# Softmax inverses turned once for two heads and applied to joined features; three more places for up weights

### Which function is being tuned?

```
# x: (1, 2048, 512); 8 heads of 64; 64 experts of width 64, top 6, capacity 256
q, k, v = heads(x @ Wq + bq), heads(x @ Wk + bk), heads(x @ Wv + bv)
weights = softmax(q @ k.T / sqrt(8))          # per head, 2048 x 2048
feats   = weights @ v                         # joined to 2048 x 512
x = layernorm(x + feats @ Wo + bo)
scores = sigmoid(x @ w_gate); top 6 of 64, normalised
y = shared_expert(x) + sum of 6 routed experts(x), each silu(g) * v @ w_down
out = layernorm(x + y)
```

### What was edited?

The inverse of a row sum is written 64 times over by one reciprocal into one half of `row_inv` (128 columns, two heads). Every second pass TensorE turns it with `spread`, for two heads at once. VectorE only empties `pv_acc` at the end of a pass; the joined features of two heads are multiplied by the inverses where they lie in `misc` (`weigh`). ScalarE's copy is gone. The sums and the reciprocal move from step 1 to step 2 of a pass, and ticks of some side jobs move. The ring of up weights has 16 places instead of 13; the three new ones lie over tiles of `base` that are written last, and the loads of pairs 13 to 15 stand behind that of pair 11. `zeros` is now in space that is used only before attention.

```diff
-        row_inv = sb("row_inv", [P, QT], F32, att)
+        row_total = sb("row_total", [P, QT], F32, att)
+        row_inv = sb("row_inv", [P, QT, 2 * D], F32, att)
-        NP, ND = 13, 6
+        NP, ND = 13 + DEFER, 6
+        for d in range(DEFER):
+            unused = base[:, 2 * (SH - 1 + d):2 * (SH + d), :].rearrange("p t n -> p (t n)")
+            up_pairs.append(unused.rearrange("p (g k h) -> p g k h", g=2, k=KC))
 # sync
-            for pair in range(NB // 2, NP - 1):
-                load_up(e, pair)
+            for pair in range(NB // 2, NP):
+                if pair != 12:
+                    load_up(e, pair)
...
+            load_up(e, 12)
 # scalar
-                if 0 <= r < LAST and u == 3:
-                    e.wait_ge(p_spread, m + 1)
-                    if m:
-                        head_out(e, m - 1)
-                    e.activation(scaled[:, :], misc[:, 0:QC], ACT.Copy).then_inc(a_spread, 1)
 # vector
+            def weigh(pair):
+                e.wait_ge(g_join, 2 * pair + 2)
+                e.wait_ge(d_feats, 16 * (pair + 1))
+                e.wait_ge(p_spread, pair + 1)
+                e.tensor_tensor(feats[:, pair % (H // 2), :], feats[:, pair % (H // 2), :], misc[:, 0:QC],
+                                ALU.mult).then_inc(v_feats, 1)
-                    e.wait_ge(a_spread, mv + 1)
-                    e.tensor_tensor(scaled[:, :], pv_acc[:, 0:QC], scaled[:, :], ALU.mult).then_inc(v_scaled, 1)
+                    e.tensor_copy(scaled[:, :], pv_acc[:, 0:QC]).then_inc(v_scaled, 1)
+                if r >= 10 and r % 8 == 3:
+                    weigh(r // 8 - 1)
-                if 0 <= r < LAST and u == 1:
+                if 0 <= r < LAST and u == 2:
                     e.wait_ge(a_exp, 4 * m + 4)
-                    e.reciprocal(row_inv[:, :], row_inv[:, :]).then_inc(v_inv, 1)
+                    if m >= 2:
+                        e.wait_ge(p_spread, m // 2)
+                    e.reciprocal(row_inv[:, :, m % 2 * D:(m % 2 + 1) * D],
+                                 row_total[:, :].unsqueeze(2).to_broadcast([P, QT, D])).then_inc(v_inv, 1)
 # tensor
             def out_project(c, j):
-                head_out(e, c * H + H - 1)
-                head_out(e, c * H + H - 2)
+                e.wait_ge(v_feats, (c + 1) * H // 2)
+            def spread(pair):
+                e.wait_ge(v_inv, 2 * pair + 2)
+                wait_misc()
+                for j in range(QT):
+                    made = e.transpose(misc[:, j * P:(j + 1) * P], row_inv[:, j, :], ident[:, :])
+                made.then_inc(p_spread, 1)
+                misc_read.append((v_feats, pair + 1))
+                if r >= 10 and r % 8 == 2:
+                    spread(r // 8 - 1)
-                if 0 <= r < LAST and u == 3:
-                    e.wait_ge(v_inv, m + 1)
-                    wait_misc()
-                    for j in range(QT):
-                        made = e.transpose(misc[:, j * P:(j + 1) * P], row_inv[:, j:j + 1].to_broadcast([P, P]),
-                                           ident[:, :])
-                    made.then_inc(p_spread, 1)
-                    misc_read.append((a_spread, m + 1))
 # ticks of the side jobs at a chunk's end
-                yield from to(5)
+                yield from to(7)
                 out_project(c, 0)
-                yield from to(9)
+                yield from to(11)
                 out_project(c, 1)
...
-                    yield from to(start + 14)
+                    yield from to(start + 14 + 2 * j)
                     rank(c, j)
```

More of the change, by code:

```diff
@@ L81, in build @@
         code_row = sb("code_row", [P, NT, TOPK])
-        zeros = sb("zeros", [P, ZW])
         weight_of = sb("weight_of", [P, NT, TOPK])
@@ L128, in build @@
         bias_q = sb("bias_q", [P, KC], F32, pro)
+        zeros = sb("zeros", [P, ZW], F32, pro)
         pro.close()
@@ L165, in build @@
         scat = [sb(f"scat{j}", [P, TOPK], U32, att) for j in range(2)]
+        row_inv = sb("row_inv", [P, QT, 2 * D], F32, att)
         att.close()
-        NB, NY, NU = 8, 4, 4
+        NB, NY, NU, DEFER = 8, 4, 4, 3
         late = ExitStack()
@@ L195, in build @@
         hit = [sb(f"hit{i}", [P, 2, 2, TOPK], U32, moe) for i in range(2)]
-        NP, ND = 13, 6
+        NP, ND = 13 + DEFER, 6
         rows_hi.append(sb("rows_hi2", [P, KC, CAP], F32R, moe))
         rows_lo.append(sb("rows_lo2", [P, KC, CAP], F32R, moe))
-        up_pairs += [sb(f"up_pair{i}", [P, 2, KC, 2 * HE], F32, moe) for i in range(NB // 2, NP - 2)]
+        up_pairs += [sb(f"up_pair{i}", [P, 2, KC, 2 * HE], F32, moe) for i in range(NB // 2, 11)]
         down_w += [sb(f"down_w{i}", [2 * HE, C], F32, moe) for i in range(NB // 2, ND)]
-        up_pairs += [sb(f"up_pair{i}", [P, 2, KC, 2 * HE], F32, moe) for i in range(NP - 2, NP)]
+        up_pairs += [sb(f"up_pair{i}", [P, 2, KC, 2 * HE], F32, moe) for i in range(11, 13)]
         moe.close()
@@ L220, in build @@
         a_xhi, a_whi, a_khi, a_qhi, a_vhi = (sem(f"act_{n}") for n in ("x_hi", "w_hi", "k_hi", "q_hi", "v_hi"))
-        a_exp, a_phi, a_copy, a_spread = (sem(f"act_{n}") for n in ("exp", "p_hi", "p_copy", "spread"))
+        a_exp, a_phi, a_copy = (sem(f"act_{n}") for n in ("exp", "p_hi", "p_copy"))
         a_x1t, a_score = sem("act_x1_turned"), sem("act_score")
@@ L225, in build @@
             "x_lo", "w_lo", "k_lo", "q_lo", "v_add", "v_lo"))
-        v_min, v_lo, v_sum, v_inv, v_scaled = (sem(f"dve_{n}") for n in ("min", "p_lo", "sum", "inverse", "scaled"))
+        v_min, v_lo, v_sum, v_inv, v_scaled, v_feats = (sem(f"dve_{n}") for n in (
+            "min", "p_lo", "sum", "inverse", "evacuated", "feats"))
         v_resid, v_norm = sem("dve_resid"), sem("dve_norm")
@@ L240, in build @@
         d_resid = [sem(f"dma_resid{j}") for j in range(QT)]
-        DEFER = 3
         SH = NT // 2 - DEFER
         NI = SH + E
+        for d in range(DEFER):
+            unused = base[:, 2 * (SH - 1 + d):2 * (SH + d), :].rearrange("p t n -> p (t n)")
+            up_pairs.append(unused.rearrange("p (g k h) -> p g k h", g=2, k=KC))
         d_r, d_up = [sem(f"dma_rows{b}") for b in range(NB)], [sem(f"dma_up{b}") for b in range(NP)]
@@ L491, in load_up @@
                 attention_over(e)
-                if pair == NP - 3:
+                if pair == 10:
                     head_out(e, NCH * H - 1)
-                if pair >= NP - 2:
+                if 11 <= pair < 13:
                     e.wait_ge(p_proj, 2 * NCH)
@@ L499, in load_up @@
                     e.wait_ge(d_st_late, 32)
-                if pair == NP - 1:
+                if pair == 12:
                     for j in range(2):
@@ L680, in sync @@
                 load_rows(e, n)
-            loaded, ups = SH + NU, NP - 1
+            load_up(e, 12)
+            loaded, ups = SH + NU, NP
             for n in range(SH - 2, NI):
@@ L774, in chunk_end @@
                 scatter(c, 0, 5)
-                yield from to(P1 + 15)
+                yield from to(P1 + 17)
                 count(c, 1)
@@ L1242, in route @@
             def route(c, j, clock, start):
-                for tick, part in ((6, score_experts), (8, choose), (10, mark), (12, mark_any), (15, pick_rank),
-                                   (16, write_codes), (17, find_place), (19, find_slots), (21, sum_top), (23, share)):
+                for tick, part in ((6, score_experts), (8, choose), (10, mark), (12, mark_any), (15 + 2 * j, pick_rank),
+                                   (16 + 2 * j, write_codes), (17 + 2 * j, find_place), (19 + 2 * j, find_slots),
+                                   (21 + 2 * j, sum_top), (23 + 2 * j, share)):
                     yield from clock(start + tick)
                     part(c, j)
+            def weigh(pair):
[4 more added lines that the diff above has]
+                                ALU.mult).then_inc(v_feats, 1)
             def last_end(c):
                 to = ticks()
+                yield from to(after(-1, 0))
+                weigh(NCH * H // 2 - 1)
                 yield from to(after(-1, 1))
@@ L1271, in chunk_end @@
                 to = ticks()
-                yield from to(6)
+                yield from to(8)
                 add_resid(c, 0)
-                yield from to(8)
+                yield from to(9)
                 measure(c, 0)
-                yield from to(10)
+                yield from to(12)
                 add_resid(c, 1)
-                yield from to(12)
+                yield from to(13)
                 measure(c, 1)
@@ L1336, in vector @@
                     low_v(NS - 1)
-                if 0 <= r < LAST and u == 1:
+                if 0 <= r < LAST and u == 2:
                     e.wait_ge(a_exp, 4 * m + 4)
-                    e.tensor_tensor(row_inv[:, :], row_sum[:, m % 2, :, 0], row_sum[:, m % 2, :, 1],
+                    if m:
+                        e.wait_ge(v_inv, m)
```

(10 more changed lines are left out.)

### Where does the old version spend its time?

The page is one execution under the profiler, slowest core; times in us unless marked ns, Lnnn a source line. Parts: engine busy times, 40 slices in busy tenths (PEclk is TensorE's granted clock), DMA queues, the critical chain, the costliest instruction groups (busy, mean ns, idle before and its releaser), DMA issues. The chain is left out here.

```text
span 1311.1 us, 24164 instructions
## 1 busy us (share of the span) xinstructions
PE 1262.3 (96%) x8128; PEld 1064.0 (81%) x8128; DVE 991.4 (76%) x1891; ACT 921.2 (70%) x1643; POOL 513.8 (39%) x508
## 2 busy tenths in 40 slices
PE   7999999999999999999999999999879999999897
PEld 5888899899889889889889889989757777777542
DVE  5623688789889889889879879979666666676377
ACT  5422588788778778778878878868615777778334
POOL 0002222334434434434524524524442656666312
PEclk9999999999999999999999999999999999999899
DMA  8788366113324424424424424444378999986598
GB/s 277 262 280 295 134 222 219 44 36 104 126 87 131 129 79 132 138 69 132 148 66 136 148 63 138 131 144 161 104 284 321 372 367 374 341 312 242 204 428 344
DMA packets 90952, 253.14 MB, mean 193 GB/s; under 512 B 16825, under 2 KB 39481, under 8 KB 87505
## 3 DMA queue, kind: packets, MB, share of 16 engines
q1 hardware_dynamic: 70608, 196.78, 45.1%
q0 software_dynamic: 17920, 50.62, 10.0%
q10 hardware_dynamic: 2304, 4.20, 0.8%
HBM read 177.87 MB, written 134.91 MB: 239 GB/s over the span
## 5 line engine op out<-in xcount | busy, mean ns | idle before, releaser
L963 ACT ACTIVATE p_hi<-slot 128x512 fp32r<-128x512 f32 x512 | 279.7, 598 | 99.3 <-PE slot L1590 92.2
L803 POOL TENSOR_TENSOR p_lo<-prob,p_hi 128x512 fp32r<-128x512 f32 x128 | 166.0, 1297 | 444.5 <-ACT prob L965 442.5
L1603 PE MATMUL slot<-k_stack,q_stack 128*128 128x512 f32 x1024 | 300.2, 415 | 0.0
L980 ACT ACTIVATE prob<-prob,row_min 128x1024 f32<-128x1024 f32 x256 | 297.2, 1161 | 0.1
L1303 DVE TENSOR_TENSOR p_lo<-slot,p_hi 128x512 fp32r<-128x512 f32 x384 | 250.9, 681 | 59.4 <-ACT p_hi L963 46.6
L1590 PE MATMUL slot<-ident,prob 128*128 128x128 f32 x2048 | 266.0, 273 | 1.3 <-ACT prob L980 1.3
L1628 PE MATMUL pv_acc<-p_hi,v_pair 128*128 128x256 f32 x1024 | 263.0, 290 | 2.6 <-POOL p_lo L803 1.8
L1628 PE MATMUL pv_acc<-p_lo,v_pair 128*128 128x256 f32 x1024 | 253.6, 281 | 0.0
L1590 PEld LDWEIGHTS slot<-ident,prob 128*128 128x128 f32 x2048 | 229.2, 141 | 2.2 <-issue 1.7
L1628 PEld LDWEIGHTS pv_acc<-p_hi,v_pair 128*128 128x128 f32 x1024 | 192.6, 188 | 16.1 <-issue 5.6
L1628 PEld LDWEIGHTS pv_acc<-p_lo,v_pair 128*128 128x128 f32 x1024 | 192.8, 188 | 12.9 <-issue 3.3
(11 more groups left out here) (194 smaller groups left out, 1984.6 us busy)
## 6 DMA issues: line engine op xcount, KB each, us to landing
disp_hbm<-zero_hbm SPq DMA_DIRECT2D x64, 518.0 KB, 6.5
rows_all<-disp_hbm SPq DMA_DIRECT2D x64, 518.0 KB
y_hbm<-zero_hbm SPq DMA_DIRECT2D x48, 512.0 KB
got<-y_hbm SPq DMA_DIRECT2D x15, 1536.0 KB, 17.6
q_stack<-q_hbm SPq DMA_DIRECT2D x128, 128.0 KB, 3.1
up_pair<-in_L_ffn_w_up SPq DMA_DIRECT2D x32, 512.0 KB
down_w<-in_L_ffn_w_down SPq DMA_DIRECT2D x32, 256.0 KB
q_hbm<-q_hi SPq DMA_DIRECT2D x8, 512.0 KB, 2.7
```

The lines of the kernel that those rows point to most:

```text
L803: e.tensor_tensor(p_lo[1][:, 2:4, :], prob[:, m % 2, :, (4 * u + 2) * P:(4 * u + 4) * P], p_hi[1][:, 2:4, :].bitcast(F32), ALU.subtract).t ...
L963: e.activation(p_hi[b][:, two, :], view[:, two, :], ACT.Copy).then_inc(a_phi, 1)
L980: e.activation(keys, keys, ACT.Exp, bias=row_min[:, me % 2, j, 1:2], scale=-1.0, accum_out=row_sum[:, me % 2, j, half:half + 1]).then_inc( ...
L1603: made = e.matmul(slot[:, n * BANK:(n + 1) * BANK], qs[:, part, j * P:(j + 1) * P], k_stack[:, ms % H, keys], start=part == 0, stop=part == 1)
```

### What were the times without the change?

| what | value |
|---|---|
| time, median of 3 | 1310.79 us |
| the profiled execution's own time; span | 1312.92 us; 1311.1 us |
| TensorE busy | 1262.3 us (96%) |
| VectorE busy | 991.4 us (76%) |
| ScalarE busy | 921.2 us (70%) |
| GpSimd busy | 513.8 us (39%) |
| head passes run from, to (first and last spreading) | 161.7 us, 938.5 us |
| a load of a pair of up weights | 512 KB |

### What was expected?

The prediction took TensorE's instruction stream to bound the 64 head passes. From 1310.8 us: less 7.0 (spreading), plus 2 (stalls), less 1.5 (up loads), plus 0.5 (last multiplication) gives 1304.8, say 1305 us, between 1293 and 1322.

### What happened to the run time?

Run time went up by 2.8%.

The changed kernel takes 1347.62 us (median of 8; 1344.62 to 1349.52) where the kernel before took 1310.69 us (median of 8): a ratio of 1.0278, 95% interval 1.0265 to 1.0291. It is slower by 36.9 us.

A forecast was written before the change was run, and what follows sets the result against it.

The forecast's parts named there:

- the size of the long reciprocal: VectorE, each attention pass: reciprocal over 128 elements a partition estimated at 0.95 us, 0.79 us more a pass.
- The added multiplication: VectorE, attention: one more 128x256 multiplication for every two passes, 422 ns, so 0.21 us a pass.
- that the lateness would be caught up, with 2 us of stalls: Attention passes: most of VectorE's lateness caught up before TensorE asks for the slot; 2 us of stalls allowed in all.
- VectorE's 1.6 us of idle time a pass: Attention: of a 12.5 us pass VectorE has 1.6 us free, of which the new work takes 1.0 us.
- that the step it stands in helps: Attention pass: the long reciprocal stands ahead of a step where VectorE turns out only one half of the low parts.
- the 7.0 us of spreading: TensorE in attention: 32 spreadings instead of 64, 0.22 us each, save 7.0 us on the path.
- what lies behind attention: After attention: three more up loads gain 1.5 us (at most 4.3), less 0.5 us for the last multiplication.
- The way to the other side: Attention: VectorE holds up the low parts, TensorE loses 0.3 us in each of 64 passes, 19 us, about 1322 us.
- Its chance, 0.29: Whole kernel: the chance given to slower was 0.29, against 0.57 for faster and 0.14 for no change.
- an engine forecast at 95% busy: VectorE in attention, busy for 87.07 of 100 us before, was forecast to end near 95% busy.

### Why was the prediction wrong?

The prediction said 1305 us, between 1293 and 1322; the kernel takes 1347.62 us, 36.9 us more than before.

**The main cause.** The reciprocal over 128 elements a partition (953 ns, before 166 ns) on a VectorE that has little room left in the chunks where normalising and routing run beside attention. With the reciprocal taken over 2 elements and spread by a copy of 227 ns, and all else of the change kept, the kernel takes 1316.8 us: 30.8 of the 36.9 us are gone. The way is seen in the trace: VectorE runs the reciprocal, a routing step and the low part one behind the other (399.23, 400.10, 400.51 us), and TensorE's scores need the slot that the low part empties. At 401.33 us TensorE has waited 0.52 us for it. From the first to the last emptying of `pv_acc` TensorE is idle for 39.0 us where it was idle for 4.3 us: 16.3 us in waits for low parts of VectorE, 13.5 us in waits for two other operations of VectorE (the normalised rows, and the late multiplication, which must have read the bank `misc` before the rank product writes it), 7.6 us in waits for GpSimd's low part. With the short reciprocal these are 4.8, 2.2 and 8.1 us.

**Right: the size of the long reciprocal.** It was estimated at 0.95 us, from 166 ns for 2 elements and 553 ns for 64; it takes 953 ns. The added multiplication was put at 422 ns and takes 406 ns.

**Wrong: that the lateness would be caught up, with 2 us of stalls.** This is the step that failed. The prediction counted VectorE's 1.6 us of idle time a pass as room, let 1.0 us go into it, and allowed 2 us. In the first eight passes, which have no normalising and routing beside them, it came out so: with the long reciprocal TensorE is busy for all of 92.3 us. In the later chunks it did not: eight passes take 105.7 us where they took 100.3 us, and TensorE is idle for 5.3 us, in seven waits. The 1.6 us was an average over passes with different work beside them.

The old order has more room: the kernel before with the long reciprocal alone takes 1323.4 us, so 50.4 us of added work cost 13.7 us, which is still much more than 2. In the new order there is less room. The late multiplication cut to 2 columns, 8.4 us of VectorE, gave 9.9 us, 6.7 us of it in the passes; the reciprocal shortened, 35.8 us of VectorE, gave 30.8 us. Of the 43.6 us in 500 that VectorE is idle, 26.1 us is VectorE standing at the emptying of `pv_acc` until TensorE's product is done, in one case for 3.78 us behind the output projection; whether work could be moved into these waits, no run shows.

**Wrong: that the step it stands in helps.** Moved from step 1 to step 2 in the kernel before, the long reciprocal makes 1326.2 us instead of 1323.4 us, and the intervals overlap. What does help is cutting it: two pieces of 551 ns in two steps give 1335.2 us, 12.4 us better with more work. So length of the block (or the later step of its second half) and VectorE's total both count; how they share the 31 us is open.

**Right, but outweighed: the 7.0 us of spreading.** Where nothing stalls it is seen: the first eight passes, with four spreadings fewer, take 92.4 us instead of 93.5 us, 1.1 us less, where 4 x 0.22 = 0.9 us was forecast. But even with the short reciprocal the kernel is 7.1 us slower than the kernel before, which took 1309.7 us beside it, so about 14 us of other losses stand against that saving. Most of them are waits in that kernel's trace: between the first and the last emptying TensorE is idle for 15.7 us, 11.4 us more than before, 8.1 us of it until GpSimd's low part and 7.2 us until VectorE. 3.1 us come back when GpSimd's scatters start two ticks later, where their places are ready; the wait for GpSimd is then 4.1 us. What makes VectorE late there no run took apart; its wait behind the output projection and the copy of 227 ns are candidates.

**Nearly nothing: what lies behind attention.** The prediction gave 1.0 us net. From the last emptying of `pv_acc` to the end it was 369.3 us and is 367.3 us. But the kernel before with only a longer reciprocal, without the three new places, has 1320.6 - 953.8 = 366.8 us there, so no gain can be put down to the places.

**The way to the other side** was named rightly: VectorE holds up the low parts. It was priced at 0.3 us a pass, 19 us; TensorE's idle time grew by 34.7 us, 0.54 us a pass on average, and not by low parts alone. Its chance, 0.29, was too low for an engine forecast at 95% busy whose low parts TensorE needs in every step.

### What carries over to other kernels?

An engine's idle share is an average, and not room for new work everywhere: here the long reciprocal cost nothing in the first eight passes (92.4 us with it and with the short one) and 4.2 us in eight passes that have side jobs beside them (105.7 us with it, 101.5 us with the short one). Look at the stage in which the engine has the most to do, and at what waits for it there. Repeating a value by an expensive operation pays for every copy: compute it once and copy it (here 166 + 227 ns instead of 953 ns). When ticks of a side job move on one engine, look at every engine that takes its result by a tick of its own.

### What did the runs show of the hardware?

A reciprocal's time goes by the elements a partition that it writes, though its input is one value repeated: 166 ns for 2, 551 ns for 64, 953 ns for 128, or (953 - 166) / 126 = 6.2 ns an element, while a copy of the same 128x128 took 227 ns. The Trainium skill, VectorE: DVE Perf Modes, section "First, the fixed hardware budget", says that the reciprocal runs as an iterative divide with a repeat count. That the reciprocal took 953 ns where a copy of as many elements took 227 ns fits that; how often it repeats, no run here shows.
